# Rotary projection from one product, half-heads exchanged by ScalarE, first subtraction on GpSimd, bias added in the output stage

### What does this kernel compute?

```python
h = _L0_tok_ref(x, ...)
h = jnp.concatenate([cls_tok broadcast, h], axis=1)
h = h + _L0_attn_ref(_layernorm(h), wq_w, wq_b, wk_w, wk_b, wv_w, wv_b, wo_w, wo_b)
...
# in _L0_attn_ref; HD = 16, ROPE_BASE = 2500
def apply_rope(inputs, positions, base_frequency):
    fraction = 2 * jnp.arange(0, head_dim // 2) / head_dim
    sinusoid = positions[..., None] / base_frequency ** fraction
    first, second = jnp.split(inputs, 2, axis=-1)
    return jnp.concatenate([first * cos - second * sin, second * cos + first * sin], axis=-1)
q = apply_rope((x @ wq_w + wq_b).reshape(b, l, NH, HD), pos, ROPE_BASE)
k = apply_rope((x @ wk_w + wk_b).reshape(b, l, NH, HD), pos, ROPE_BASE)
v = (x @ wv_w + wv_b).reshape(b, l, NH, HD)
...
return ctx @ wo_w + wo_b
```

### Which lines change?

The rotary attention gets a projection function of its own. Weight columns are laid out so that, in each group of 128, the first 64 rows of the product hold the first halves of eight heads and the other 64 the second halves. TensorE forms this product once. ScalarE copies its two halves of partitions, exchanged, into another PSUM tile (`ps_swap`); VectorE forms `plain` from the product, the turned part in place in `ps_swap`, and adds them. Both wait for ScalarE's exchange. The first difference (`rest`) moves from VectorE to GpSimd. `ps`, `plain` and `full` have three buffers in place of two. A step is stored by four transfers instead of two, and the loops are unrolled. The addition of the output bias to `h` moves to `attend_out`, where GpSimd makes it for each tile after the tile was normalised. The rotary weights in the kernel have 3 x 256 columns instead of 5 x 256.

```diff
-def project(c, tag, w, qkb, vb, cls, heads, rope=None, first=False, bias=None):
+def project(c, tag, w, qkb, vb, cls, heads, first=False):
...
                     for ch in range(DC):
                         mm = pe.matmul(ps[:, k % 2, :], w[:, ch, which * D + gg * P:which * D + gg * P + P],
                                        c.xt[:, ch, b, 1:S + 1], start=ch == 0, stop=ch == DC - 1)
-                    if rope:
-                        at = (3 + which) * D + gg * P
-                        for ch in range(DC):
-                            mm = pe.matmul(ps_rot[:, k % 2, :], w[:, ch, at:at + P],
-                                           c.xt[:, ch, b, 1:S + 1], start=ch == 0, stop=ch == DC - 1)
                     mm.then_inc(qk_mm, 1)
...
-                    if rope:
-                        dve.scalar_tensor_tensor(out=plain[:, k % 2, :], in0=ps[:, k % 2, :],
-                                                 scalar=qkb[:, gg, which:which + 1], in1=cos[:, which, :],
-                                                 op0=ALU.add, op1=ALU.mult).then_inc(turn_ok, 1)
-                        dve.scalar_tensor_tensor(out=turned[:, k % 2, :], in0=ps_rot[:, k % 2, :],
-                                                 scalar=qkb[:, gg, 2 + which:3 + which], in1=sin[:, which, :],
-                                                 op0=ALU.add, op1=ALU.mult).then_inc(turn_ok, 1)
-                        done += turns
+                    if cls and which == 1:
                         dve.wait_ge(turn_ok, b * per_image + done)
-                        dve.tensor_tensor(full[:, k % 2, 1:], plain[:, k % 2, :], turned[:, k % 2, :],
-                                          ALU.add).then_inc(full_ok, 1)
-                    else:
-                        if cls and which == 1:
-                            dve.wait_ge(turn_ok, b * per_image + done)
-                        dve.tensor_scalar(full[:, k % 2, 1:], ps[:, k % 2, :], qkb[:, gg, which:which + 1],
-                                          QSCALE if which == 0 else 1.0, ALU.add, ALU.mult).then_inc(full_ok, 1)
+                    dve.tensor_scalar(full[:, k % 2, 1:], ps[:, k % 2, :], qkb[:, gg, which:which + 1],
+                                      QSCALE if which == 0 else 1.0, ALU.add, ALU.mult).then_inc(full_ok, 1)
...
                     pool.wait_ge(mid_ok, b * 4 + (k + 1))
                     pool.tensor_tensor(lo[:, k, span(k)], rest[:, k % 2, span(k)], mid[:, k, span(k)],
                                        ALU.subtract).then_inc(lo_ok, 1)
-                    if bias is not None:
-                        h = c.h[:, bass.ds(b * NQ + k, 1), :].rearrange("p a n -> p (a n)")
-                        pool.tensor_tensor(h, h, bias[:, :], ALU.add)
-            if bias is not None:
-                pool.tensor_tensor(c.h[0:B, NT, :], c.h[0:B, NT, :], bias[0:B, :], ALU.add)
+
+
+def project_rotary(c, tag, w, qkb, vb, heads, rope):
+
+    nc = c.nc
+    DEEP = 3
+    HALF, QUARTER = P // 2, P // 4
+    steps = B * 4
+    with c.stage() as st:
+        full = c.sbuf(st, f"{tag}_full", [P, DEEP, S + 1], F32)
+        rest = c.sbuf(st, f"{tag}_rest", [P, 2, S + 1], F32)
+        parts = heads.parts
+        lo, mid, hi = parts[:, 0], parts[:, 1], parts[:, 2]
+        kcls = c.sbuf(st, f"{tag}_kcls", [P, DC, B], F32)
+        va = heads.va
+        cos, sin = rope
+        plain = c.sbuf(st, f"{tag}_plain", [P, DEEP, S], F32)
+        ps = c.psum(st, f"{tag}_ps", [P, DEEP, S])
+        ps_v = c.psum(st, f"{tag}_ps_v", [P, 2, S])
+        ps_swap = c.psum(st, f"{tag}_ps_swap", [P, 2, S])
+        ps_c = c.psum(st, f"{tag}_ps_c", [P, S])
...
+        @block.sync
+        def _(sp):
+            def store(n):
+                b, k = n // 4, n % 4
+                which, gg = k // 2, k % 2
+                dst = (c.qd, c.kd[S + 1])[which]
+                sp.wait_ge(hi_ok, n + 1)
+                sp.wait_ge(mid_ok, n + 1)
+                sp.wait_ge(lo_ok, n + 1)
+                for half in range(2):
+                    for i in range(2):
+                        at = half * HALF + i * QUARTER
+                        sp.dma_start(dst[b, 2 * gg + i, :, half * HD // 2:(half + 1) * HD // 2].rearrange(
+                            "i d h t -> (d h) i t"), parts[at:at + QUARTER, :, k, span(k)]).then_inc(stored[k], 16)
+                if (b, k) in ((1, 1), (1, 3)):
+                    g = k // 2
+                    sp.wait_ge(stored[0], 16 + heads.step_stores)
+                    load_queries(sp, c, 0, g, heads.qs[g], heads.loaded[g])
+                elif (b, k) in ((1, 2), (2, 0)):
+                    g = b - 1
+                    sp.wait_ge(stored[2], 16 + heads.step_stores)
+                    load_keys(sp, c, 0, g, heads.ks[g], heads.loaded[g])
+
+            for i in range(4):
+                sp.sem_inc(stored[i], 16)
+            for n in range(steps):
+                store(n)
+
+        @block.tensor
...
+            for n in range(steps):
+                b, k = n // 4, n % 4
+                which, gg = k // 2, k % 2
+                if n >= DEEP:
+                    pe.wait_ge(plain_ok, n - DEEP + 1)
+                    pe.wait_ge(swap_ok, 2 * (n - DEEP + 1))
+                for ch in range(DC):
+                    mm = pe.matmul(ps[:, n % DEEP, :], w[:, ch, which * D + gg * P:which * D + gg * P + P],
+                                   c.xt[:, ch, b, 1:S + 1], start=ch == 0, stop=ch == DC - 1)
+                mm.then_inc(qk_mm, 1)
+                if n >= 2:
+                    pe.wait_ge(v_ok, n - 1)
+                for ch in range(DC):
+                    mm = pe.matmul(ps_v[:, n % 2, 0:D], c.xt[:, ch, b, 1 + k * P:1 + k * P + P],
+                                   w[:, ch, 2 * D:3 * D], start=ch == 0, stop=ch == DC - 1)
+                mm.then_inc(v_mm, 1)
+
+        @block.vector
+        def _(dve):
+            def plain_part(n):
+
+                which, gg = n % 4 // 2, n % 2
+                dve.wait_ge(qk_mm, n + 1)
+                dve.wait_ge(swap_ok, 2 * (n + 1))
+                if n >= DEEP:
+                    dve.wait_ge(full_ok, n - DEEP + 1)
+                dve.scalar_tensor_tensor(out=plain[:, n % DEEP, :], in0=ps[:, n % DEEP, :],
+                                         scalar=qkb[:, gg, which:which + 1], in1=cos[:, which, :],
+                                         op0=ALU.add, op1=ALU.mult).then_inc(plain_ok, 1)
+
+            def turned_part(n):
+
+                which, gg = n % 4 // 2, n % 2
+                dve.wait_ge(swap_ok, 2 * (n + 1))
+                dve.scalar_tensor_tensor(out=ps_swap[:, n % 2, :], in0=ps_swap[:, n % 2, :],
+                                         scalar=qkb[:, gg, 2 + which:3 + which], in1=sin[:, which, :],
+                                         op0=ALU.add, op1=ALU.mult).then_inc(turned_ok, 1)
+
+            def values(n):
+                b, k = n // 4, n % 4
+                if n == 0:
+                    dve.wait_ge(v_ones, 2)
+                dve.wait_ge(v_mm, n + 1)
+                dve.tensor_tensor(va[:, b:b + 1, :, k, :, 0:HD].rearrange("p a g h d -> p (a g) h d"),
+                                  ps_v[:, n % 2, 0:D].rearrange("p (g h d) -> p g h d", g=G, d=HD),
+                                  vb[:, :].rearrange("p (g h d) -> p g h d", g=G, d=HD), ALU.add).then_inc(v_ok, 1)
+
+            def add(n):
+
+                b, k = n // 4, n % 4
+                which, gg = k // 2, k % 2
+                if n >= DEEP:
+                    dve.wait_ge(rest_ok, n - DEEP + 1)
+                if which == 1:
+                    dve.tensor_copy(full[:, n % DEEP, 0:1], kcls[:, gg, b:b + 1]).then_inc(kcls_in, 1)
+                    dve.wait_ge(kcls_in, b * 2 + gg + 1)
+                dve.wait_ge(plain_ok, n + 1)
+                dve.wait_ge(turned_ok, n + 1)
+                dve.tensor_tensor(full[:, n % DEEP, 1:], ps_swap[:, n % 2, :], plain[:, n % DEEP, :], ALU.add
+                                  ).then_inc(full_ok, 1)
+
...
+            for n in range(steps):
+                plain_part(n)
+                turned_part(n)
+                values(n)
+                add(n)
+
+        @block.scalar
+        def _(act):
+            def swap(n):
+
+                act.wait_ge(qk_mm, n + 1)
+                if n >= 2:
+                    act.wait_ge(full_ok, n - 1)
+                for at in (0, HALF):
+                    back = HALF - at
+                    act.activation(ps_swap[at:at + HALF, n % 2, :], ps[back:back + HALF, n % DEEP, :], ACT.Copy
+                                   ).then_inc(swap_ok, 1)
+
+            def first_part(n):
+                k = n % 4
+                act.wait_ge(full_ok, n + 1)
+                act.wait_ge(stored[k], n // 4 * heads.step_stores + 16)
+                act.activation(hi[:, k, span(k)], full[:, n % DEEP, span(k)], ACT.Copy).then_inc(hi_ok, 1)
+
+            def second_part(n):
+                k = n % 4
```

(171 more changed lines are left out.)

### What does the profiler show before the change?

How to read it: one execution, slowest core, us unless ns; L and a number is a source line. 1 busy time by engine, 2 the same in 40 slices (tenths; PEclk the granted TensorE clock), 3 DMA queues, 4 the chain that set the end, 5 groups by cost and what they waited for, 6 DMA issues and landing times. The chain is left out here.

```text
span 1849.4 us, 34139 instructions
## 1 busy us (share of the span) xinstructions
PE 1455.2 (79%) x10564; PEld 873.9 (47%) x10565; DVE 1368.8 (74%) x4508; ACT 827.3 (45%) x2060; POOL 653.9 (35%) x1242
## 2 busy tenths in 40 slices
PE   8699998979998769999664876776767767666666
PEld 4133334545554536666442544544455435444555
DVE  5588865667774851111258999999999999899994
ACT  3277774225665222222244444555445455454442
POOL 3300000352221023333104345564464655455550
PEclk9699998989999879999796577766777777776767
DMA  6322214342331701111351103100030012200000
GB/s 166 105 60 63 67 42 164 87 117 55 74 77 54 293 13 43 39 41 39 101 154 51 30 10 84 30 10 21 18 98 8 10 30 69 68 1 13 1 1 14
DMA packets 72663, 111.92 MB, mean 61 GB/s; under 512 B 8941, under 2 KB 58279, under 8 KB 71725
## 3 DMA queue, kind: packets, MB, share of 16 engines
q1 hardware_dynamic: 68748, 101.44, 19.0%
q0 software_dynamic: 3744, 8.42, 1.5%
HBM read 73.86 MB, written 37.52 MB: 60 GB/s over the span
## 5 line engine op out<-in xcount | busy, mean ns | idle before, releaser
L1795 DVE MATCH_REPLACE8 top_left<-top_next,top_left 128x65 f32<-128x65 f32 (+15 forms) x768 | 322.1, 427 | 0.0
L1790 DVE MAX8 top_next<-top_left 128x8 f32<-128x65 f32 (+15 forms) x768 | 300.7, 432 | 0.0
L1229 POOL TENSOR_TENSOR top_e<-top_e,top_left 128x33 f32<-128x33 f32 (+3 forms) x254 | 188.6, 764 | 203.4 <-DVE top_left L1795 203.3
L1516 ACT ACTIVATE top_e<-top_ps_s,top_neg_max 128x129 f32<-128x129 f32 (+15 forms) x256 | 125.6, 491 | 195.4 <-POOL top_neg_max L1694 190.6
L838 DVE TENSOR_REDUCE tok_less<-tok_ps_s 128x1 f32<-128x512 f32 x256 | 160.2, 683 | 38.8 <-PE tok_ps_s L679 38.8
L1359 PE MATMUL top_ps_pt<-ident,top_e 128*128 128x128 f32 x640 | 140.8, 349 | 28.7 <-issue 17.2
L2666 DVE TENSOR_TENSOR moe_hid<-moe_act_gate,moe_ps_h 128x512 f32<-128x512 f32 x39 | 26.8, 688 | 164.0 <-ACT moe_act_gate L2627 164.0
L838 DVE TENSOR_REDUCE rot_less<-rot_ps_s 128x1 f32<-128x128 f32 (+3 forms) x256 | 118.4, 488 | 38.6 <-PE rot_ps_s L682 35.3
L816 ACT ACTIVATE tok_et<-tok_ps_st 128x1024 f32<-128x1024 f32 x128 | 124.1, 1021 | 42.5 <-PE tok_ps_st L714 42.1
L2566 PE MATMUL moe_ps_h<-moe_w,moe_rows_t 128*128 x312 | 142.7, 601 | 0.3 <-DVEq L2495 0.3
L1528 ACT ACTIVATE top_prob_t<-top_ps_pt 128x128 f32<-128x128 f32 (+3 forms) x256 | 104.4, 431 | 69.2 <-PE top_ps_pt L1359 68.5
(11 more groups left out here) (389 smaller groups left out, 3217.8 us busy)
## 6 DMA issues: line engine op xcount, KB each, us to landing
moe_w<-in_moe_w SPq DMA_DIRECT2D x3, 4096.0 KB, 22.8
last_xs<-zeros SPq DMA_DIRECT2D x1, 5120.0 KB, 21.3
moe_got<-moe_ys SPq DMA_DIRECT2D x8, 512.0 KB, 6.5
top_vs<-v_by_position SPq DMA_DIRECT2D x16, 256.0 KB
k_parts<-rot_parts SPq DMA_DIRECT2D x16, 192.4 KB, 3.2
rot_ks<-k_parts SPq DMA_DIRECT2D x16, 192.4 KB
top_ks<-k_parts SPq DMA_DIRECT2D x16, 192.4 KB
q_parts<-tok_parts SPq DMA_DIRECT2D x16, 192.0 KB, 2.9
```

Of the source, the lines that this page charges most:

```text
L1229: eng.tensor_tensor(e[:, U % KEPT, 0:w], e[:, U % KEPT, 0:w], left[:, U % 4, 0:w], ALU.subtract).then_inc(prob_ok, 1)
L1516: act.activation(e[:, U % KEPT, 0:keys(U)], row(U), ACT.Exp, bias=neg_max[:, U % 4:U % 4 + 1]).then_inc(e_ok, 1)
L1790: dve.max(next8[:, U % 2, step // 2, :], left[:, U % 4, 0:keys(U)]).then_inc(pick, 1)
L1795: ins = dve.match_replace(left[:, U % 4, 0:w], next8[:, U % 2, step // 2 - 1, :], left[:, U % 4, 0:w], 0.0)
```

### What were the times without the change?

| | before |
|---|---|
| median of 3 runs | 1850.89 us (1850.33 to 1852.44) |
| profiled execution, own time | 1851.23 us |
| its span | 1849.4 us |
| PE busy | 1455.2 us (79%) |
| DVE busy | 1368.8 us (74%) |
| ACT busy | 827.3 us (45%) |
| POOL busy | 653.9 us (35%) |
| mean granted clock | 0.821 |

### Did it help?

Faster: a run takes 0.6% less time than it did.

| | before | after |
|---|---|---|
| median | 1852.44 us (1850.33 to 1859.13, 5 runs) | 1839.61 us (1835.45 to 1844.23, 5 runs) |
| span of the profiled execution | 1849.4 us | 1842.5 us |
| granted clock in it | 0.821 | 0.811 |

The ratio is 0.994, with a 95% interval of 0.9924 to 0.9955: about 11 us faster, where 24 had been forecast, and outside the range. The profiled execution after is the slowest of its five. The runs under Experiments were timed in a later series, in which the kernel before had a median of 1849.40 us (1844.94 to 1857.57, 23 runs); their ratios are to that.

What follows compares the result with a forecast made beforehand. The prediction took TensorE to bound the rotary projection at 4.30 us a step; 26 us saved by 2.70 us steps, less about 1.3 for the exchange and perhaps 0.5 for bias and alignment, gave -24 us: 1827 us, range 1820 to 1836.

Steps and rivals of the forecast that it cites:

- TensorE set the pace before: Rotary projection: twelve matmul passes, eight of 512 columns and four of 256, take 4.30 us a step; VectorE waits at half.
- A step would take 2.70 us: Rotary projection: four engines need 2.3 to 2.6 us a step, 2.7 with hand-overs; 16 steps save 26 us.
- the 1.3 us that the exchange of the half-heads was to add at the start: Start of the rotary projection: the exchange adds about 1.3 us before the first product.
- Moving the bias to the output stage: Output stage: the bias and the stage's changed alignment together add perhaps 0.5 us.
- The tail, expected unchanged: End of the rotary projection, after the last sum: no change expected.
- The one transfer queue: Rotary projection's stores: two took 1.24 us of the queue a step, four at most 2.5, fitting but for head loads.
- The other side: Rotary projection: GpSimd's subtractions, four-store queue and VectorE disturb each other, step over 4.4 us, 1856 us; slower given 0.02.

### Why was the prediction right on the old pace and wrong on the new one?

**TensorE set the pace before: right.** The argument was that twelve matmul passes of a step last 4.30 us and that VectorE waits for them at half of the steps. The trace has it waiting at 15 of 16 steps, which makes the argument stronger (waits of the kernel before in the stage):

```profile
DVE rot_full L398 <- PE rot_ps_rot L345: 9.9, 8, 1.3
DVE rot_plain L401 <- PE rot_ps_rot L345: 9.0, 7, 2.1
```

The changed kernel with its product formed twice went back to 4.31 us a step and 1853.3 us, against 1839.6 without the repetition. So the main cause of the gain is the second product that is gone.

**A step would take 2.70 us: wrong, and this is the step that failed.** The prediction took the busy times of four engines, 2.3 to 2.6 us a step, added a little for hand-overs and applied the result to all 16 steps. Undisturbed, a step is even shorter: with the stores no longer in the way, 15 steps took 38.8 to 38.9 us, 2.59 us each. But in the changed kernel they took 49.2 us, 3.28 us each. The bfloat16 parts of a step lie in one of four slots until SyncE's stores of them have landed in DRAM, and ScalarE waited 11.9 us for such landings before it could reuse a slot. At 4.30 us a step a slot was needed again after 17.2 us; at 2.6 us after 10.4. In this time must fit the splitting of a step over ScalarE and GpSimd (5.2 us in the worst case seen), the store's turn in the queue behind the loads of whole heads for the attention (2.5 us there), its issue (1.7 us for four transfers) and its landing, which takes 2.1 us in the median of all stores but 8.2 there and 9.3 at worst. The prediction saw the loads in the queue, set their price to nothing, and had no term for the slots.

The trace of the kernel before held the warning. Its slot with the latest landing was taken for 16.3 us, within the 17.2 of the old pace but not within 10.4. And its projection of the token attention, with the same four slots at 2.99 us a step, already waited 13.9 us for stores.

Two runs settle this. With the head loads issued after all stores, the waits fell from 11.9 to 0.4 us, the worst landing from 9.3 to 3.5 us, and the 15 steps to 38.9 us. With seven slots in place of four and the same transfers, stores landed up to 9.5 us after their issue, the waits were 0.4 us, the steps took 38.8 us and the kernel 1829.8 us, against 1849.4 of the kernel before in the same series. The first run won nothing in total (1842.1 us), because the loads then delayed the start of the attention by 6.8 us and a transfer in it by about 7.

The Trainium skill says, in "DMA: Bandwidth & Descriptors", section "Queues, rings and completion order", that each DMA engine consumes the descriptors of a ring in ring order. The landings agree as far as they go: with head loads among the stores a store took up to 9.3 us, without them at most 3.5. It was the last of a step's four transfers alone that was late; the other three landed within 4.3 us. Which DMA engine was late, and why that transfer, is not seen here.

**The balance:** 15 x (3.28 - 2.70) = 8.7 us of the forecast's 24 were lost there. The two traces show 15.3 us saved from the first sum to the last, 1.0 us ahead of it and 0.9 us lost behind it, 15.4 us up to the first row maximum of the attention. The measured medians differ by 12.8 us, and by about 11 by the ratio.

**The small terms:** the 1.3 us that the exchange of the half-heads was to add at the start did not show. The first sum came 1.0 us sooner after the first product than before, as the exchange needs only the first product and the second, which the old sum waited for, is gone. Moving the bias to the output stage, feared at up to 0.5 us, changed nothing that can be told from noise: the kernel before with this move alone measured 1.0006 of its time (0.9992 to 1.002). The tail, expected unchanged, grew by 1.0 us from the last sum to the first matmul of the attention (8.4 against 7.4 us). The one transfer queue was taken to be fast enough: four stores cost 4 x 0.43 = 1.7 us of it where two cost 1.2, and with seven slots it issued for 6.4 us after the last difference was ready. There the tail took 12.6 us, which is why even that kernel stayed short of 24 us (19.6 us by the medians of its series). The Trainium skill, "Perfetto Trace Analysis", section "What 'DMA-bound' means", counts an issuing sequencer whose track is solid with transfers as a limit of its own; the last 8.4 us of the queue in that run look like this.

**What stays open:** the remaining 2.6 to 4 us between the stage's 15.4 us and the measured gain. In the profiled execution after, the slowest of five, the unchanged code behind the projection took 1454.6 us against 1443.6 before, at a mean clock of 0.811 against 0.821. Three other kernels, unchanged there, took 1446.6 to 1447.5 us, one of them with TensorE even less busy in the projection. Of the 11.0 us, 6.4 arose far from the change, in the attention of layer 1: its first and last `top_raw` lie 823.6 us apart against 817.2 before, and 817.4 to 820.6 in four other kernels. The medians leave room for no more than about 4 of the 11 us, so most of it belongs to the execution. Whether the rest belongs to the change is not shown; the mean granted clock was 0.811 to 0.817 in all five executions of the changed kernel and 0.818 to 0.828 in the 23 of the kernel before.

**The other side:** the strongest case against the change was that GpSimd's two differences, the four stores and VectorE disturb each other until a step takes over 4.4 us. It was not seen. For 128x512 the differences took 1.14 us (`rest`) and 1.16 (`lo`, as before), VectorE's products 0.75, as before.

### What carries over to other kernels?

A ring of buffers that is emptied by DMA has to be judged by the new pace, not by the old: multiply slots by the new step time, subtract the work between filling and issue and the store's turn in the queue, and the rest must cover the worst landing, not the median. The trace of the old kernel shows how long a slot is taken, and another stage with the same ring may already show the wait. When a stage gets faster, look for the transfers that share its queue with the stores; moving them later only moves the wait if the next stage needs them at once, while more slots for the waiting buffer (here three of them, alive in that stage alone) remove it. Both were run here. Then look at the time that the queue itself takes for issuing.

### What did the runs show of the hardware?

- Half the partitions do not halve a copy: ScalarE took 570 ns for 64x512 from PSUM and 597 ns for 128x512 from PSUM (`rot_pv_rows` in the attention).
- A store of half the rows costs more than half the time of the issuing queue: 0.43 us against 0.61.
- When the projection stalled, the granted clock of TensorE fell with it: 1.00 from 353 to 361 us, 0.72 from 361 to 370 and 0.50 (the 1.2 GHz level) from 370 to 380, where it had no matmul.

Windows of the changed kernel (stretch and its length, busy us and instructions of PE, PEld, DVE, ACT and POOL, granted clock, DMA share, GB/s):

```profile
353.00:361.00 8.00, 7.14 (x22) 3.69 (x20) 2.98 (x5) 1.15 (x3) 2.14 (x2) 1.00 0.81 220
361.00:370.00 9.00, 2.08 (x4) 1.18 (x4) 4.74 (x9) 5.15 (x10) 4.35 (x4) 0.72 0.51 144
370.00:380.00 10.00, 0.00 (x0) 0.00 (x0) 2.49 (x5) 4.48 (x8) 7.80 (x7) 0.50 0.49 118
```

Even from 353 to 361 us, while ScalarE waited for a store, the DMA engines as a whole were busy 0.81 of the time, not 1.00: a store can be late although they are not all busy.
